# Four-layer Fourier/spline/sign convolution network: layers 1 to 3 re-ordered, without clamped sides, centring and the round trip of layer 3's input

**Profile.** One profiled execution on the slowest core, in us unless ns is written; L12 is line 12 of the kernel. 1 busy time (PEld: TensorE's weight loads), 2 busy tenths in 40 slices (PEclk: granted clock), 3 DMA queues, 4 the chain that ended last, 5 costly groups with the idle time before them and its releaser, 6 DMA issues. The chain is left out here.

```text
span 1008.7 us, 17558 instructions; the slowest of 8 cores (993.5 to 1008.7 us)
## 1 busy us (share of the span) xinstructions
PE 723.1 (72%) x6818; PEld 499.2 (49%) x6826; DVE 584.9 (58%) x1600; ACT 368.3 (37%) x665; POOL 160.1 (16%) x121
## 2 busy tenths in 40 slices
PE   3999998953745666666556566546887978879767
PEld 3999898952423333333333333331443534457756
DVE  5899887932864457656555574245557574534113
ACT  3778675831211111111111110026667575813111
POOL 2465453620010000000000000020001104020000
PEclk9999898986887677676777776567988998989989
DMA  8799999992989999999999997435453426371532
GB/s 273 201 269 287 304 280 292 286 260 85 330 298 318 350 321 328 339 341 335 334 340 335 324 343 281 115 96 123 105 158 75 130 49 145 105 223 57 156 126 83
DMA packets 69522, 231.95 MB, mean 230 GB/s; under 512 B 17888, under 2 KB 42336, under 8 KB 56000
## 3 DMA queue, kind: packets, MB, share of 16 engines
q1 hardware_dynamic: 65624, 223.62, 71.9%
q0 software_dynamic: 1152, 5.77, 1.6%
q10 hardware_dynamic: 2664, 1.44, 0.6%
HBM read 193.66 MB, written 19.92 MB: 212 GB/s over the span
## 5 line engine op out<-in xcount | busy, mean ns | idle before, releaser
L685 PE MATMUL B_pm<-L_w,B_sz 128*32 128x256 f32 x2016 | 180.1, 519 | 141.1 <-DMA L_w<-in_L_conv_w 135.6
L685 PEld LDWEIGHTS B_pm<-L_w,B_sz 128*32 128x32 f32 x2016 | 80.3, 141 | 221.4 <-issue 111.1
L637 DVE TENSOR_TENSOR B_cross<-B_pm,L_diag 128x1024 f32<-128x1024 f32 x64 | 78.4, 1225 | 148.0 <-PE B_pm L685 146.7
L602 ACT ACTIVATE B_sz<-B_pd 32x256 f32<-32x256 f32 x128 | 48.0, 375 | 233.5 <-PE B_pd L666 230.8
L500 PE MATMUL A_ph<-A_fh,A_xn 128*128 128x68 f32 x1024 | 131.0, 284 | 0.0
L500 PEld LDWEIGHTS A_ph<-A_fh,A_xn 128*128 128x128 f32 x1024 | 128.9, 201 | 2.7
L642 DVE TENSOR_REDUCE B_r<-B_cross 128x128 f32<-128x1024 f32 x64 | 78.1, 1220 | 2.2
L1684 PE MATMUL C_pu<-C_cube,K_cb 128*32 128x512 f32 x384 | 57.4, 673 | 21.8 <-ACT C_cube L1322 20.9
L511 PE MATMUL A_pz<-A_rows,A_fw 128*128 128x272 f32 x256 | 71.8, 427 | 0.5 <-ACT A_rows L367 0.5
L594 POOL COPY B_t<-L_modes 128x1024 f32<-128x1024 f32 x15 | 15.6, 1041 | 329.7 <-PE B_pd L666 329.7
L367 ACT ACTIVATE A_rows<-A_ph 128x340 f32<-128x340 f32 (+1 forms) x96 | 43.9, 469 | 57.1 <-PE A_ph L500 57.1
(11 more groups left out here) (173 smaller groups left out, 1075.4 us busy)
## 6 DMA issues: line engine op xcount, KB each, us to landing
L_w<-in_L_conv_w SPq DMA_DIRECT2D x58, 2048.0 KB, 28.4
L_once<-in_x SPq DMA_DIRECT2D x14, 1024.0 KB, 13.1
L_w<-in_x SPq DMA_DIRECT2D x12, 1024.0 KB, 15.0
L_w<-in_L_conv_w SPq DMA_DIRECT2D x20, 512.0 KB, 11.1
C_copies<-C_four SPq DMA_DIRECT2D x64, 128.0 KB, 2.4
spectra<-A_z SPq DMA_DIRECT2D x126, 64.0 KB, 7.6
C_copies<-C_right SPq DMA_DIRECT2D x52, 128.0 KB, 2.3
A_x<-in_x SPq DMA_DIRECT2D x6, 1024.0 KB, 15.4
```

Of the source, the lines that this page charges most:

```text
L602: return act.activation(dst, src, ACT.Copy)
L637: dve.tensor_tensor(cross[:], P_m[half][:, :].rearrange("p (n b) -> p n b", b=8), l0.diag[:].unsqueeze(1).broadcast_to([128, 128, 8]), ALU ...
L685: ins = pe.matmul(P_m[half][kg * 32:kg * 32 + 32, at:at + 256], SZ[kw % 2][:, 2 * half + k2, hh * 4 + kg, 2 * s:2 * s + 2] .rearrange("p r ...
```

**Starting point.**

- Time, median of 3 runs: 1005.11 us (1001.78 to 1044.14)
- Profiled execution, its own time: 1010.46 us
- Its span, slowest core (4): 1008.7 us (cores 993.5 to 1008.7 us)
- TensorE busy: 723.1 us (72%)
- VectorE busy: 584.9 us (58%)
- ScalarE busy: 368.3 us (37%)
- GpSimd busy: 160.1 us (16%)

**Reference program.**

```python
# x: (64, 64, 64, 32); _gn normalises per image over h, w and groups of 2 channels
x = x + _L0_conv_ref(_gn(x), w1r, ..., w4i)   # 3-D Fourier layer, 16 modes, rfftn and irfftn over (d, h, w)
x = x + _L1_conv_ref(_gn(x), grid, W)         # per channel: sum over 8 cubic B-spline bases times W[c, k]
x = x + _L2_conv_ref(_gn(x), W, b)            # sign(x) convolved 3x3 with the sum of 4 sign(W), + sum of b
x = x + _L3_conv_ref(_gn(x), W)               # rfft2 of an image, 32x32 low modes mixed over channels, irfft2
return x
```

**Patch.**

- Sides and clamps: the left and right side of the input (two ScalarE passes per half) are gone. The copies hold the normalised input itself, and all 12 clamps are on VectorE, between a low and a high bound per partition; the square's bias takes off the clamp's resting value.
- The transposed input `XT` has three places in place of two. A pair is inverse transformed and transposed two steps ahead, and normalised in the middle of the step before its own.
- The copies of a later pair are issued half by half as the clamps of that half are done, 10 by SyncE and 6 by GpSimd; those of pair 0 by blocks of 512 columns, on three engines.
- Layer 3's input stays on chip for all four pairs (`X3[i]`, channel outermost). It isn't centred any more: a small matmul on the row means takes the mean's share off the spectra. Layer 3's forward transform of a pair comes one step after its spline (before, two).
- Banks of the ring in PSUM follow a list of uses; the places of work within a step are new. Two of the four mixing groups of the first two pairs stand within step 3. Stores and loads around the mixing are split over two queues, and outputs are issued by SyncE (before, GpSimd).

```diff
-def center(eng, st, mean, x, out):
-    eng.tensor_tensor(out.rearrange("p (g c w) -> p g c w", g=G, c=2),
-                      x.rearrange("p (w g c) -> p g c w", g=G, c=2),
-                      mean.unsqueeze(2).unsqueeze(3).broadcast_to([128, G, 2, W]),
-                      ALU.subtract).then_inc(st.s_xn, 1)
...
 def row_stats_start(dve, st, i, x):
-    xg = x.rearrange("p (w g c) -> p g w c", g=G, c=2)
     for g in range(G):
-        ins = dve.bn_stats(st.bn[:, g, :], xg[:, g])
+        ins = dve.bn_stats(st.bn[:, g, :], x[:, g * 128:g * 128 + 128])
     ins.then_inc(st.s_bn, 1)
...
+        self.low, self.high, self.shut = [pl.sb(name, [128, KG]) for name in ("low", "high", "shut")]
+        self.dc = pl.sb("dc", [128, PAIR, 128])
         self.CA, self.CB = pl.sb("ca", [128, KG, C]), pl.sb("cb", [128, KG, C])
...
+            self.link(dve, dve.tensor_scalar(self.far[rows], self.rel[rows], -1.0 if k < 2 else 1.0, None, ALU.mult))
             for g in range(self.KG):
                 knot = k * self.KG + g
                 self.link(dve, dve.tensor_scalar(self.CB[rows, g], self.ident[rows, rows], self.coef[rows, knot:knot + 1],
                                                  1.0 if k < 2 else -1.0, ALU.mult, ALU.mult))
                 self.link(dve, dve.tensor_scalar(self.CA[rows, g], self.ident[rows, rows], self.coef[rows, knot:knot + 1],
                                                  self.far[rows, g:g + 1], ALU.mult, ALU.mult))
...
+        self.link(dve, dve.tensor_scalar(self.low[:], self.rel[:], 0.0, None, ALU.min))
+        self.link(dve, dve.tensor_scalar(self.high[:], self.rel[:], 0.0, None, ALU.max))
+        self.link(dve, dve.tensor_scalar(self.shut[:], self.rel[:], -1.0, None, ALU.mult))
...
-        XT = [pl.sb(f"xt{p}", [128, 16, 128]) for p in range(2)]
-        LEFT = four[:, 2]
-        RIGHT = pl.sb("right", [128, ROW])
-        TT = pl.sb("copies", [128, 4, 4, 512])
+        XT = [pl.sb(f"xt{p}", [128, ROW])[:] for p in range(2)] + [four[:, 2]]
+        TT = pl.sb("copies", [128, 4, ROW])
         WK = [four[:, 3]] + [pl.sb(f"wk{b}", [128, ROW])[:] for b in (1, 2)]
-        QK = [pl.sb(f"cube{b}", [128, ROW])[:] for b in range(4)]
-        X3 = [pl.sb(f"x3{p}", [128, ROW]) for p in range(2)]
-        XN3 = pl.sb("xn3", [128, ROW])
-        XL = QK[1]
+        QK = [pl.sb(f"square{b}", [128, ROW])[:] for b in range(4)]
+        X3 = [pl.sb(f"x3{i}", [128, ROW]) for i in range(OP)]
         hw = pl.sb("rows", [128, 4 * 512])
         Z = [pl.sb(f"z{p}", [128, G, PAIR * M3]) for p in range(2)]
...
+        TAKEN = [("back0", 0, 2), ("turn", 0, 4), ("back0", 1, 2), ("turn", 1, 4)]
+        for i in range(OP):
+            if not end(i):
+                TAKEN.append(("back0", i + 2, 2))
+            if not first(i):
+                TAKEN.append(("rows3", i - 1, 4))
+            if not end(i):
+                TAKEN.append(("turn", i + 2, 4))
+            if last(i):
+                TAKEN.append(("mix3", 0, 2))
+            if not first(i):
+                TAKEN.append(("spectra3", i - 1, 2))
+        TAKEN += [("mix3", 2, 2), ("rows3", OP - 1, 4), ("spectra3", OP - 1, 2)]
+        TURN_OF = {(what, i): sum(t[2] for t in TAKEN[:at]) for at, (what, i, _) in enumerate(TAKEN)}
+        def bank_of(what, i, l):
+            n = TURN_OF[what, i] + l
             return n % 2, n // 2, n + 1
...
         BLOCKS = [("x1", 0), ("x1", 1), ("x1", 2), ("x3", 0), ("x1", 3), ("x3", 1), ("x3", 2), ("x3", 3)]
             eng.wait_ge(s_q, TILES * i + n + 1)
-        def copied(eng, i, half):
+        def clamped(eng, i, half):
+            eng.wait_ge(s_w, TILES * i + TILES // 2 * (half + 1))
+        def copied(eng, i, b):
             if i == 0:
-                eng.wait_ge(first_in[half], 16 * (16 - ON_SP))
-            eng.wait_ge(t4_in[half], 16 * ON_SP + 256 * i)
-        def copies(eng, half, lo, hi, sem):
-            side = (LEFT, LEFT, RIGHT[:], RIGHT[:])
+                eng.wait_ge(first_in[b], 16 * 11)
+                eng.wait_ge(first_pool[b], 16 * 5)
+            elif b % 2 == 0:
+                eng.wait_ge(sp_in[b // 2], 16 * ON_SP * i)
+                eng.wait_ge(pool_in[b // 2], 16 * (16 - ON_SP) * i)
+        def copies(eng, i, lo, hi, at, cols, sem):
             for k, w4 in [divmod(n, 4) for n in range(lo, hi)]:
-                eng.dma_start(TT[k * C:k * C + C, 2 * half:2 * half + 2, w4],
-                              side[k][w4 * C:w4 * C + C, half * 1024:half * 1024 + 1024].rearrange("q (b f) -> q b f", b=2)
+                eng.dma_start(TT[k * C:k * C + C, w4, at:at + cols], XT[i % 3][w4 * C:w4 * C + C, at:at + cols]
                               ).then_inc(sem, 16)
...
+            def replicate(i, half):
+                if half == 0:
+                    sp.wait_ge(s_tn, 2 * i + 2)
+                clamped(sp, i - 1, half)
+                copies(sp, i, 0, ON_SP, half * 1024, 1024, sp_in[half])
...
-                if not last(i):
-                    replicate(i + 1)
-            steps(sp, OP, step)
-            load_spectra3(0)
-            sp.wait_ge(s_y, 4 * OP)
+            load(0)
+            load(1)
+            sp.wait_ge(s_tn, 2)
+            for b in range(4):
+                copies(sp, 0, 0, 6, b * 512, 512, first_in[b])
+            load(2)
+            replicate(1, 0)
+            load(3)
+            replicate(1, 1)
+            replicate(2, 0)
+            replicate(2, 1)
+            store_z(sp, 0, 0, (0, 1))
+            replicate(3, 0)
+            replicate(3, 1)
+            store_z(sp, 1, 1, (0, 1))
...
-            def back(i, p):
-                pool.wait_ge(st.s_mu, i + 1)
-                pool.wait_ge(st.s_sq, i + 1)
-                if not first(i):
-                    pool.wait_ge(ring, back_use(i - 1, 3)[2])
-                center(pool, st, st.mu[:, :], X3[p][:, :], XN3[:, :])
-                if later(i):
-                    k, before, use = back_use(i - 2, 5)
-                    pool.wait_ge(free[k], before + 1)
-                row_stats_root(pool, st, i, p)
+            def replicate(i):
+                pool.wait_ge(s_tn, 2 * i + 2)
+                for half in range(2):
+                    clamped(pool, i - 1, half)
+                    copies(pool, i, ON_SP, 16, half * 1024, 1024, pool_in[half])
...
-            def step(i, p, j):
+            pool.wait_ge(s_tn, 2)
+            for b in range(4):
+                copies(pool, 0, 11, 16, b * 512, 512, first_pool[b])
+            for i in range(OP):
                 if not last(i):
                     channel_root(i + 1)
+                    replicate(i + 1)
                 else:
                     for u in range(4):
                         clear(u)
                 if not first(i):
-                    back(i - 1, 1 - p)
-            steps(pool, OP, step)
+                    row_stats_root(pool, st, i - 1, (i - 1) % 2)
...
-            def rows3(i):
-                for l in range(4):
-                    k, before, use = back_use(i, l)
+                    if b == 0 and i >= 3:
+                        act.wait_ge(s_t, 4 * (i - 2))
+                        act.wait_ge(s_sg, i - 2)
+                    act.activation(XT[i % 3][:, b * 512:b * 512 + 512], PB[k][:, :], ACT.Copy).then_inc(free[k], 1)
+            def rows3(i, parts):
+                for l in parts:
+                    k, before, use = bank_of("rows3", i, l)
                     act.wait_ge(ring, use)
                     if l == 0 and not first(i):
-                        act.wait_ge(ring, back_use(i - 1, 5)[2])
+                        act.wait_ge(ring, bank_of("spectra3", i - 1, 1)[2])
                     act.activation(hw[:, l * 512:l * 512 + 512], PB[k][:, :], ACT.Copy).then_inc(free[k], 1)
-            def after_conv(i, p, j, blocks):
-                if blocks[0] == 0 and later(i):
-                    act.wait_ge(x3_out[p], 16 * j)
-                    act.wait_ge(st.s_xn, i - 1)
+            def after_conv(i, blocks):
                 for b in blocks:
                     act.wait_ge(s_cv, 4 * i + b + 1)
-                    act.activation(X3[p][:, b * 512:b * 512 + 512], block_bank("x3", i, b)[:, :], ACT.Copy).then_inc(s_x3, 1)
+                    act.activation(X3[i][:].rearrange("q (c w) -> q w c", w=W)[:, 16 * b:16 * b + 16],
+                                   block_bank("x3", i, b)[:, :].rearrange("q (w c) -> q w c", c=C), ACT.Copy).then_inc(s_x3, 1)
             def square(i, n):
                 if n >= 4 or not first(i):
                     act.wait_ge(s_sum, TILES * i + n - 3)
-                q, w = QK[n % 4], WK[n % 3]
-                if n in CUT:
-                    copied(act, i, n // (TILES // 2))
-                    squared(act, i, n - 3)
-                    act.activation(w, TT[:, n // KG].rearrange("q w f -> q (w f)"), ACT.Relu,
-                                   bias=far[:, n % KG:n % KG + 1], scale=-1.0).then_inc(s_relu, 1)
```

(373 more changed lines are left out.)

275 lines of the change are left out of this document (95 added, 180 removed).

**Forecast.** The prediction took TensorE to set the pace in layers 1 to 3, its gaps mostly at step ends, waiting for sides and copies. Terms: -28 + 8 - 15 = -35 us, giving 970 us, 8 times in 10 between 948 and 995.

**Effect.** The edit saved 3.8% of the run time.

The changed kernel takes 966.05 us (median of 4 runs); its time is 0.9619 of that of the kernel before (95% interval 0.9566 to 0.9672), 38 us less. Ratios leave out runs in which the cores of one die show a lower clock than the others, as one of these four did (1023.54 us). Timed again beside one of the experiments it took 961.62 us, ratio 0.9608 (0.9568 to 0.9649). The experiments were timed on two chips and are compared by their ratio to the kernel before, timed beside them. The forecast was 970 us, 948 to 995.

The account below looks back on a forecast made before the run.

Parts of the forecast that it names:

- Ends of steps: At three boundaries between steps of layers 1 to 3, half the copies run under the spline: about 7 us back each.
- Neither ScalarE's lost passes ... bound a step: In the steps of layers 1 to 3, ScalarE's passes taken away were said not to bound a step; no gain counted.
- GpSimd's centring: In the steps of layers 1 to 3, GpSimd's lost centring was said not to bound a step; no gain counted.
- Work moved into the steps: Layer 3's forward transform one step earlier and two mixing groups in step 3: about 8 us more over the steps.
- Start before step 0: Before step 0, first copies come in four blocks from three queues: about 7 us back.
- Tail: After the steps, the older pair's transform (7.6 us), two mixing groups and a reload of layer 3's input leave: about 15 us.
- The strongest rival: In the steps, granted clock falls to 0.88 and TensorE waits for VectorE: gain gone, 1008 us; no chance of its own given.
- The other half of the rival: At the transposes' new place, TensorE waits for an addition VectorE does after its last clamp: 5 us per step.

**Why the prediction was right, and where its terms were not.**

The forecast of 970 us was met: 966.05 us, 38 us less than before, where 35 were forecast. The main cause, in layers 1 to 3: TensorE's idle time in the four steps fell from 32.0 to 10.3 us, which made the steps 21.0 us shorter, and the first store of the mixed spectra stands 16.8 us earlier behind the last spline sum, which made the tail 17.5 us shorter. The start before the steps stayed (+0.4 us; means of the cores, idle time on the slowest core). The forecast was the sum -28 (7 us before step 0 and 7 at each of three ends of a step) + 8 (work moved into the steps) - 15 (tail). Its places were right but for the start. That the sum came so near is in part luck: the 7 us at the start didn't come, the ends of steps held less than forecast, and waits within the steps, which the forecast had put at nothing, made up for it.

- **Ends of steps, -7 us each, from copies that no longer stand between two steps: right in kind, too large.** Before the change TensorE was idle there for 3.9, 0.2 and 3.4 us, and the matmuls behind two of these gaps ran at half speed. That is about 12 us in all, where 21 were forecast (an estimate: 7.5 us idle, and 4 us for groups of matmuls that took 1.94, 1.93, 1.94 and 1.56 us in place of 1.06 and 1.04, with the small ones beside them). The next pair's copies now land before the present step's sums are done, and these waits are gone. With the copies held back to the old place and issued from one queue alone, the steps were 22.7 us longer and the kernel took 985.46 us. That shows that the new steps need the early copies. It is no measure of the old loss, since the gaps that it opened (7.9, 3.3 and 5.0 us) are about twice the old ones.
- **"Neither ScalarE's lost passes ... bound a step": wrong.** ScalarE was busy for 27.0 to 36.5 us of old steps of 44.3 to 57.0 us, so it looked free. But within the old steps TensorE waited 13.1 us for ScalarE's squares, 9.4 of them for squares right behind the side and clamp passes that the change takes off ScalarE; in the new steps it waits 1.6. With the old passes put back into the changed kernel (28 of 1024 columns, results unused) and nothing else, the steps were 14.3 us longer and the kernel took 977.31 us. There TensorE, in order, waited for banks that ScalarE emptied behind those passes (4.5 and 3.0 us), not for the squares, and ran the matmuls behind a wait at half speed. In both, the place of a pass in the engine's list counted, not the engine's share. For GpSimd's centring, named beside ScalarE's passes, no wait speaks: none of TensorE's in the steps, old or new, ends on GpSimd.
- **Late copies and ScalarE's passes overlap, and they are not shown to be all.** Undone each alone they cost 22.7 and 14.3 us, both together 30.1 us. TensorE is then as idle over the steps as before the change (30.1 and 32.0 us), but in other waits, so their shares of the 21.0 us stay open. So does the share of waits that neither run brings back: before the change TensorE waited 9.8 us in the steps for VectorE's statistics and signs, and now not at all. The new places of that work, and of ScalarE's copies behind the sign convolution, for which ScalarE waited 26.8 us in the old steps and not at all in the new, were not tried by themselves.
- **Work moved into the steps, +8 us: right.** With both undone, the steps were 9.1 us longer than before the change, with 10.6 us more of TensorE busy.
- **Start before step 0, -7 us: failed.** It measured +0.4 us. The first clamp did come about 8 us earlier, counted from the start of the layers, but ScalarE, one of the three engines that issue the first copies, was at that from 662 to 678 us and made the first square at 681. With its share given to SyncE the start was 7.0 us shorter, but the kernel slower, 971.51 us: 44 copies filled 28 us of SyncE's list, the third pair's images stood behind them, and TensorE waited 14.8 us for these. With the images ahead of the copies the start stayed at 36.3 us, the steps at 179.7, and the kernel took 956.90 us, beside 961.62 for the changed kernel timed with it. So the 7 us were there, and ScalarE's list took them.
- **Tail, -15 us: right in size, 17.5 measured, but half of its reason failed.** Of the 15 us, 7.6 were to come from the older pair's transform that leaves the tail. In the trace before, that transform ran under the first store of the mixed spectra, and TensorE, done with both transforms, still waited 2.6 us for the store's way back; it was not on the path. The gain is ahead of the store: two mixing groups in place of four (6.4 us in place of 17.0, waits included), and the last pair's sign convolution (7.8 us) now under the store, where the older transform had stood. This is read from the chains of waits of the two kernels; none of it was tried by itself.
- **The strongest rival, 1008 us, did not come.** It had the granted clock fall when the gaps close. It rose in three of the four steps, from 0.93, 0.89, 0.93 and 0.93 to 0.90 and three times 1.00, as fewer matmuls stood behind a long wait; with the copies held back and gaps open again it was 0.87, 0.95, 0.94 and 0.96. That fits TensorE doing the moved work, some 10 us, in the same busy time (171.4 and 171.5 us). The other half of the rival, a wait for VectorE's addition at the transposes' new place, measured 1.7 us in all four steps, not 5 in each. The rival's own terms, 8 us in each of four steps on top of 970, make 1002 us, not 1008.

Carried to the numbers: forecast -7 before step 0, -21 + 8 in the steps and -15 behind them; measured +0.4, -21.0 and -17.5.

**What to carry to other kernels.**

Ask of an engine with a low share what it does last for the one that sets the pace, and what stands in its list ahead of that: 29 us of unused ScalarE passes cost 14.3 us though ScalarE had 67 us of idle time in the steps of the changed kernel. A gap on TensorE can cost more than its length: behind gaps of 3.4 and 3.9 us here the matmuls ran at half speed, so closing them paid twice. Before work is counted as a gain because it leaves a stretch, look whether it stood on the path: the 7.6 us transform here ran under a store. Before copies are given to a queue, count what waits behind them in that list: the same 20 copies moved from ScalarE to SyncE made the kernel slower or faster, depending only on whether one load stood behind or ahead of them.

**What the runs showed of the hardware.**

- Issuing is not free. 44 copies of 64 KB took 28.0 us of SyncE's list, 0.64 us each, while one landed 2 us after its issue (median); on ScalarE's list 20 of them took 15.5 us in the changed kernel, 0.58 to 0.99 us each. The Trainium skill ("DMA: Bandwidth & Descriptors", section "Issuing engines are not separate DMA queues") says that issuing from several engines saves only the time to initiate a DMA, "which is usually small relative to the DMA itself". Here it wasn't small: it set the start of step 0.
- ScalarE's copy from PSUM is slower where its output is scattered. Layer 3's input was written in a row before and is now written 64 elements apart (groups of the steps: count, busy us, mean ns, idle before), before and changed:

```profile
L1307 ACT ACTIVATE C_x<-C_pa 128x512 f32<-128x512 f32 x12 | 7.2, 598 | 26.9 <-remote 17.1 <-PE C_pa L1639 9.7
```
```profile
L1248 ACT ACTIVATE C_x<-C_pa 128x512 f32<-128x512 f32 x12 | 12.5, 1090 | 0.0
```

The same 512 columns take 1090 in place of 598 ns, 5.3 us more over the steps, where no wait of TensorE or VectorE ends on them; in the tail TensorE waited 1.1 us for the last of them.
